# The first image's attention energies computed inside the mixture-of-experts stage

### Which function is being tuned?

```python
x = x + _L0_conv_ref(_ln_c(x), ...)
t = t + _L0_ffn_ref(_ln_t(t), ...)              # MoE: 8 experts in 4 pairs, and a shared one
x = x + _L1_conv_ref(_ln_c(x), Wq, Wk, Wv, gamma)
t = t + _L1_ffn_ref(_ln_t(t), ...)

def _L1_conv_ref(x, Wq, Wk, Wv, gamma):         # N = 576 positions of an image
    q = jnp.einsum('bhwc,cd->bhwd', x, Wq).reshape(B, N, -1)
    k = jnp.einsum('bhwc,cd->bhwd', x, Wk).reshape(B, N, -1)
    v = jnp.einsum('bhwc,cd->bhwd', x, Wv).reshape(B, N, C)
    energy = jnp.einsum('bid,bjd->bij', k, q)
    attn = jax.nn.softmax(energy, axis=-1)
    out = jnp.einsum('bij,bjc->bic', attn, v)
    return gamma * out.reshape(B, H, W, C)
```

### Which lines change?

Image 0's energies are cut into ten halves of one matmul each (128 rows by 288 columns) that stand between the MoE's units 46 to 58, seven in bank 4 and three in bank 7, the bank through which `back` brings the MoE's results to the residual. VectorE takes each half's maximum right after it, and after unit 59 joins the halves' maxima with two small reductions. Image 0's row of maxima is transposed between the last two down products, and ScalarE's copy of it stands in the MoE's instruction order. Turn -1 is gone: its transposes follow the MoE directly, and the last chunk's way back and its residual move to block 1 of turn 0. So that Q and K of image 0 are there by unit 46, the statistics, normalisation, transposes and projections of the first two images start 2 units earlier on the whole, and the DMAs of their Q and K one chunk earlier.

```diff
@@ -794,8 +796,19 @@
-        STATS_AT, RSTD_AT, NORM_AT = (22, 37), (26, 42), (30, 48)
-        FIRST_T, FIRST_QK = (34, 36, 38), (40, 42, 44, 46)
+        STATS_AT, RSTD_AT, NORM_AT = (20, 37), (25, 42), (28, 46)
+        FIRST_T, FIRST_QK = (32, 34, 36), (38, 40, 42, 44)
+        FIRST_E = ((46, 4), (47, 7), (48, 4), (50, 4), (52, 4), (52, 7), (54, 4), (56, 4), (57, 7), (58, 4))
+        JB = [(k * P, min(P, SS - k * P)) for k in range(NB_SS)]
+        def energy_halves(u):
+            return [j for j, (at, _) in enumerate(FIRST_E) if at == u]
+        def halves_in(b, u):
+            return max((j + 1 for j, (at, b_) in enumerate(FIRST_E) if b_ == b and at < u), default=0)
         FILLS, QK_FILLS = 27, 15
         def rows_to(sp, n):
...
@@ -848,6 +861,11 @@
                 for c in range(4, CHUNKS):
                     sp.wait_ge(t_ok, (NB2 - 1) * (c - 1))
                     spread(sp, c)
+                    if c in (CHUNKS - 3, CHUNKS - 2):
+                        n = c - CHUNKS + 3
+                        sp.wait_ge(k0, QK_FILLS)
+                        sp.wait_ge(sth, 2 * (n + 1))
+                        rows_to(sp, n)
                     for k in range(4 * (c - 4), min(4 * (c - 3), SLOTS // (SR * 12))):
                         sp.dma_start(slots[k * SR * 12:(k + 1) * SR * 12, :].rearrange("(p t) c -> p t c", t=12),
                                      zrow[:SR]).then_inc(zf4, 16)
...
@@ -855,11 +873,6 @@
                         first = SLOTS + (c - 8) * P * 12
                         sp.dma_start(slots[first:first + P * 12, :].rearrange("(p t) c -> p t c", t=12),
                                      zrow).then_inc(zf4, 16)
-                    if c >= CHUNKS - 2:
-                        n = c - CHUNKS + 2
-                        sp.wait_ge(k0, QK_FILLS)
-                        sp.wait_ge(sth, 2 * (n + 1))
-                        rows_to(sp, n)
                 sp.wait_ge(zf4, 16 * ZFILLS)
         def moe_tensor(pe):
...
@@ -910,11 +923,32 @@
                     nc.tensor.matmul(o, gu_w[0][:, w], lT[:, at], start=False, stop=False)
                     nc.tensor.matmul(o, gu_w[1][:, w], hT[:, at], start=False, stop=True).then_inc(qkh, 1)
+                def first_energy(j):
+                    u, b = FIRST_E[j]
+                    k, h = divmod(j, 2)
+                    if j == 0:
+                        pe.wait_ge(qk_in[0], 32)
+                        pe.wait_ge(sth, 4)
+                    if halves_in(b, u):
+                        pe.wait_ge(eh_mx, halves_in(b, u))
+                    if b == 7:
+                        pe.wait_ge(R_ok, u // NB2 - 1)
+                    nc.tensor.matmul(bank[b][:, :HALF], K[0][:, k * P:(k + 1) * P], Q[0][:, h * HALF:(h + 1) * HALF],
+                                     start=True, stop=True).then_inc(eh_ps, 1)
+                def first_row():
+                    pe.wait_ge(mx0, 1)
+                    for k, (i0, _) in enumerate(JB):
+                        last = nc.tensor.transpose(psum[1][:, i0:i0 + P], mx[0][:, k:k + P], ident)
+                    last.then_inc(mT, 1)
                 def back(c):
                     pe.wait_ge(yS, c + 1)
                     if c:
                         pe.wait_ge(R_ok, c)
+                    if c < CHUNKS - 1 and halves_in(7, NB2 * (c + 1) + LAG + 1):
+                        pe.wait_ge(eh_mx, halves_in(7, NB2 * (c + 1) + LAG + 1))
                     for t in range(3):
                         last = nc.tensor.transpose(bank[7][:, t * P:(t + 1) * P], y4[c % 2][:, t * P:(t + 1) * P], ident)
                     last.then_inc(zt, 1)
...
@@ -932,6 +966,10 @@
                         first_transposes(FIRST_T.index(u))
                     if u in FIRST_QK:
                         first_qk(*divmod(FIRST_QK.index(u), 2))
+                    for j in energy_halves(u):
+                        first_energy(j)
+                    if u == UNITS + 1:
+                        first_row()
                 return back
         def moe_scalar(act):
...
@@ -967,6 +1005,9 @@
                         act.wait_ge(qkh, j + 1)
                         nc.scalar.activation(sH[j // 2][:, j % 2 * HALF:(j % 2 + 1) * HALF], bank[4][:, :HALF], ACT.Copy,
                                              scale=konst[:, K_SGN:K_SGN + 1]).then_inc(shh, 1)
+                    if u == UNITS + 1:
+                        act.wait_ge(mT, 1)
+                        nc.scalar.activation(K[0][64:65, :SS], psum[1][0:1, :SS], ACT.Copy).then_inc(mH, 1)
                     c, k = divmod(u - LAG + 1, NB2)
                     if k == 0 and c >= 1:
                         channels(c - 1)
...
@@ -1017,6 +1058,20 @@
                     at = slice(h * HALF, (h + 1) * HALF)
                     nc.vector.scalar_tensor_tensor(sQK[n][:, at], bank[4][:, :HALF], konst[:, K_SGN + 1:K_SGN + 2],
                                                    sH[n][:, at].bitcast(F32), ALU.mult, ALU.subtract).then_inc(sth, 1)
+                def first_maximum(j):
+                    k, h = divmod(j, 2)
+                    dve.wait_ge(eh_ps, j + 1)
+                    nc.vector.tensor_reduce(half_mx[:, k, h:h + 1], bank[FIRST_E[j][1]][:, :HALF], AX.X,
+                                            ALU.max).then_inc(eh_mx, 1)
+                def first_maxima():
+                    dve.wait_ge(eh_mx, len(FIRST_E))
+                    dve.wait_ge(k0, FILLS)
+                    m = JB[-1][1]
+                    nc.vector.tensor_reduce(mx[0][:, :NB_SS - 1], half_mx[:, :NB_SS - 1, :], AX.X, ALU.max)
+                    nc.vector.tensor_reduce(mx[0][:m, NB_SS - 1:NB_SS], half_mx[:m, NB_SS - 1, :], AX.X,
+                                            ALU.max).then_inc(mx0, 1)
                 f = Steps(dve, dve5)
                 for u in range(UNITS + 1):
...
@@ -1034,6 +1089,10 @@
                         first_low(FIRST_T.index(u))
                     if u in FIRST_QK:
                         first_stack(*divmod(FIRST_QK.index(u), 2))
+                    for j in energy_halves(u):
+                        first_maximum(j)
+                    if u == UNITS - 1:
+                        first_maxima()
                     if u == UNITS - 7:
                         nc.vector.tensor_copy(tri[:], konst[:, K_TRI:K_TRI + P]).then_inc(k6, 1)
                         nc.vector.tensor_copy(ones[:], konst[:, K_ONE:K_ONE + P]).then_inc(k6, 1)
...
@@ -1296,10 +1350,10 @@
                 def maximum(n, k):
                     m = JB[k][1]
-                    dve.wait_ge(e_ps, NB_SS * n + k + 1)
+                    dve.wait_ge(e_ps, NB_SS * (n - 1) + k + 1)
                     if k == 0 and n >= 2:
                         dve.wait_ge(mT, n - 1)
-                    nc.vector.tensor_reduce(mx[n % 2][:m, k:k + 1], halves(psum[e_pair(n, k)], m), AX.XY,
+                    nc.vector.tensor_reduce(mx[n % 2][:m, k:k + 1], halves(psum[1], m), AX.XY,
                                             ALU.max).then_inc(mx_ok, 1)
                 def stack(n):
...
@@ -1448,14 +1502,15 @@
                 d.base = BEFORE * NORM_STEPS
                 residual = moe_vector(dve)
-                dve.wait_ge(k0, FILLS)
-                for n in range(-1, B):
+                low_row(0)
+                low_halves(-1)
+                for n in range(B):
                     stats = n + 2 if n in (0, 1) else behind(n, 3)
                     for k in range(NB_SS):
                         if 0 <= n + 1 < B:
                             maximum(n + 1, k)
-                        if n == -1 and k == 1:
+                        if n == 0 and k == 1:
                             residual(CHUNKS - 1)
                         if k == 0 and 0 <= n < B - 2:
                             stack(n + 2)
...
@@ -1633,7 +1688,8 @@
                     nc.scalar.activation(route("lx", g), route("lx", g), ACT.Exp).then_inc(ex6, 1)
                 moe_scalar(act)
-                for n in range(-1, B):
+                high_halves(-1)
+                for n in range(B):
                     g = behind(n, 4)
                     for k in range(NB_SS):
                         if 0 <= n < B:
...
@@ -1789,19 +1845,16 @@
                 def energies(n, k):
-                    if k and n:
-                        pe.wait_ge(mx_ok, NB_SS * n + k)
-                    elif k >= 2:
-                        pe.wait_ge(mx_ok, k - 1)
-                    elif k == 0:
+                    if k:
+                        pe.wait_ge(mx_ok, NB_SS * (n - 1) + k)
+                    else:
                         pe.wait_ge(qk_in[n % 2], 32 * (n // 2 + 1))
                         if n >= 3:
                             pe.wait_ge(no_max, 16 * (n - 2))
-                        if n:
-                            pe.wait_ge(mL, n)
+                        pe.wait_ge(mL, n)
                     i0 = JB[k][0]
                     for h in range(2):
```

(20 more changed lines are left out.)

### What did one profiled run look like?

The page is one execution under the profiler, slowest core; times in us unless marked ns, Lnnn a source line. Parts: engine busy times, 40 slices in busy tenths (PEclk is TensorE's granted clock), DMA queues, the critical chain, the costliest instruction groups (busy, mean ns, idle before and its releaser), DMA issues.

```text
span 424.4 us, 6350 instructions
## 1 busy us (share of the span) xinstructions
PE 357.6 (84%) x2077; PEld 304.5 (72%) x2077; DVE 276.3 (65%) x894; ACT 152.6 (36%) x327; POOL 172.0 (41%) x188
## 2 busy tenths in 40 slices
PE   5966776986999999999879999997898873999870
PEld 5966775974788788888569999997898641983420
DVE  5836894862334756765664868675766686359996
ACT  2221163436233324433344554854653610430000
POOL 5760051000677865665104560101064763007773
PEclk9999999999999999999955999999999788899995
DMA  8940430004538835473010111110010112951335
GB/s 182 274 148 5 99 131 2 2 0 108 130 75 294 226 76 151 148 205 75 1 28 2 37 35 38 37 29 7 2 38 20 37 45 90 322 215 43 107 87 154
DMA packets 29454, 39.29 MB, mean 93 GB/s; under 512 B 4504, under 2 KB 24793, under 8 KB 29150
## 3 DMA queue, kind: packets, MB, share of 16 engines
q1 hardware_dynamic: 24910, 32.05, 27.7%
q0 software_dynamic: 1728, 3.54, 2.7%
q10 hardware_dynamic: 2784, 3.29, 2.2%
HBM read 22.92 MB, written 12.93 MB: 84 GB/s over the span
## 4 chain that ended last, share of the span: by engine, by line
PE 46%; POOL 10%; DVE 8%; DMA 5%; issue 4%; ACT 4%; POOLq 0%; SPq 0%; DVEq 0%; ACTq 0%
PE ps L892 8%; PE ps L1836 6%; POOL xn L1250 4%; PE ps L868 4%; PE ps L869 4%; PE ps L870 4%; PE ps L1982 3%; PE ps L1804 3%; DVE mx L1302 2%; PE ps L1816 2%; POOL wide L1250 2%; POOL slots L1218 2%; POOL xe_all L824 2%; PE ps L1823 1%; PE ps L1994 1%
## 5 line engine op out<-in xcount | busy, mean ns | idle before, releaser
L824 POOL TENSOR_TENSOR xe_all<-wide,wstage 128x384 f32<-128x384 f32 x48 | 48.4, 1010 | 70.4 <-DMA wide<-combine_w 38.1
L984 DVE TENSOR_TENSOR xe_all<-ps,xe_all 128x384 f32<-128x384 f32 x48 | 26.7, 556 | 48.5 <-POOL xe_all L824 48.4
L159 POOL TENSOR_TENSOR rstd<-sm,neg_half 128x9 f32<-128x9 f32 x10 | 18.1, 1806 | 97.1 <-DVE sm L153 72.8
L946 ACT ACTIVATE wstage<-ps 128x384 f32<-128x384 f32 (+1 forms) x60 | 29.4, 490 | 65.8 <-PE ps L870 65.8
L868 PE MATMUL ps<-wide,gu_w 128*128 128x384 f32 x108 | 49.6, 459 | 3.0 <-DVE xe_all L984 1.5
L1836 PE MATMUL ps<-V,wide 128*128 128x129 f32 x400 | 52.1, 279 | 0.0
L1836 PEld LDWEIGHTS ps<-V,wide 128*128 128x128 f32 x400 | 49.1, 194 | 0.1
L892 PE MATMUL ps<-xe_all,wd 128*128 128x384 f32 x120 | 48.1, 485 | 0.0
L1880 PE MATMUL ps<-ew,xTd 128*128 128x512 f32 x72 | 37.5, 658 | 3.6 <-DVE R L1546 3.5
L1302 DVE TENSOR_REDUCE mx<-ps 128x1 f32<-128x576 f32 (+1 forms) x40 | 29.8, 749 | 14.5 <-PE ps L1804 14.4
L1546 DVE SCALAR_TENSOR_TENSOR R<-ps,dense_w,R 128x128 f32<-128x128 f32 x144 | 38.3, 341 | 1.2 <-PE ps L1880 1.1
(11 more groups left out here) (260 smaller groups left out, 777.6 us busy)
## 6 DMA issues: line engine op xcount, KB each, us to landing
wide<-combine_w SPq DMA_DIRECT2D x24, 384.0 KB, 5.5
slots<-xe_all SPq DMA_DIRECT2D x7, 768.0 KB, 7.1
xe_all<-slots SPq DMA_DIRECT2D x16, 192.0 KB, 4.0
slots<-wide ACTq DMA_DIRECT2D x16, 192.0 KB, 2.8
xall<-in_x SPq DMA_DIRECT2D x8, 288.0 KB, 6.0
out<-R SPq DMA_DIRECT2D x9, 192.0 KB, 2.2
Q<-sQK SPq DMA_DIRECT2D x8, 144.0 KB, 2.4
K<-sQK SPq DMA_DIRECT2D x8, 144.0 KB, 2.5
```

The costliest lines, as they stand in the source:

```text
L824: nc.gpsimd.tensor_tensor(t4[v % 2], cB[c % 2][:, u % NB2, :], s4[u % 2], ALU.mult).then_inc(t_ok, 1)
```

### How long did it take before?

| | before |
|---|---|
| median of 3 runs | 427.61 us (426.77 to 427.80) |
| profiled execution | 426.19 us, span 424.4 us |
| PE busy | 357.6 us (84%), 2077 matmuls |
| DVE busy | 276.3 us (65%) |
| ACT busy | 152.6 us (36%) |
| mean granted TensorE clock | 0.946 |
| row maxima (L1302, DVE, 128x576) x40 | 29.8 us, mean 749 ns |
| energies (L1804, PE) x80 | 21.9 us, idle before them 4.4 us |

### What did the forecast say?

TensorE was taken to bound the kernel up to the MoE's end. Saving 7.29 - 1.4 - 0.56 - 1.0 = 4.3 us, 0.8 lost, clock about even, about 4 us left: 423.7 us, 8 times in 10 between 420.5 and 427.2.

### What happened to the run time?

The edit saved 1.5% of the run time.

The changed kernel takes 421.33 us (median of 4 runs, 419.36 to 422.52) against 427.19 us for the kernel before on the same chip; the ratio is 0.9854 with a 95% interval of 0.9815 to 0.9894. On a second chip it took 420.24 against 426.46 us, ratio 0.9860 (0.9807 to 0.9913). So it is about 6 us faster, 2 us more than predicted, and inside the predicted range.

What follows compares the result with a forecast made beforehand.

Steps and rivals of the forecast that it cites:

- TensorE is full in the MoE: Up to the MoE's end: TensorE has no slack, busy all 9.00 us of 190 to 199 at clock 1.00.
- the ten halves of image 0's energies add 1.4 us: In the MoE: two energy matmuls take 0.28 us, so ten lengthen it by 1.4 us; maxima fit VectorE's idle third.
- the transposes of the row of maxima 0.56 us: In the MoE: transposing image 0's row of maxima on TensorE takes 0.56 us at the full clock.
- Image 1's first energies come 4.3 us sooner: From the MoE to turn 0: 7.29 us off the path, less 1.4, 0.56 and 1.0 us, saves 4.3 us.
- 1.0 us that stay behind it: After the last down product: six transposes, 0.7 us, and the end of the row's 1.4 us, about 1.0 us.
- 0.8 us are lost again: In turn 0: the last chunk's way back, and image 2's projection perhaps waiting for copies of the transposes, lose 0.8 us.
- a little to the loss: Clock in turns 0 and 1: gain and loss set equal, leaning slightly to loss; about 4 us of saving remain.
- Gain and loss by the clock are equal: Turns 0 and 1: some 1 us gained by full-clock first products, set against a later fall that may last into turn 1.
- TensorE's half clock costs a half where it is busy throughout: In turn 1, TensorE busy 8.80 of 9.00 us: every microsecond at half clock costs a half.
- The way to slower: MoE and turn 1: halves hold TensorE up 0.5 us ten times, low clock moves to turn 1: about 429.5 us; slower 0.11.

Runs made afterwards that it cites:

- VectorE's new order in turn 0: Changed kernel, second block's maxima ahead of stacking image 2's Q and K, last residual and statistics later: 417.90 us; in the kernel before, without the residual, 424.81 us.
- two small edits more: Changed kernel with VectorE's new order in turn 0, plus halves' maxima ahead of normalisations and turn 0's moments behind the row's low part: 416.71 us, ratio 0.9782.

### Why was the prediction right, and where its size was off?

The changed kernel takes 421.3 us where 423.7 was predicted (range 420.5 to 427.2), against 427.2 us before. The main cause of the gain is in two parts. A stage in which image 0's energies and their maxima took turns (turn -1) was taken off the way from the MoE to the first image's attention (turn 0); that is worth about 3.2 us net by the traces (2.3 us by the medians) when TensorE's clock is held up in both kernels by matmuls that nobody reads, put into its waits. And TensorE's stretch at half clock behind the MoE shrank from 20.5 to 6.8 us, worth another 2.8 us by the traces (about 3.5 by the medians). The parts are known to about a microsecond each.

- *TensorE is full in the MoE, so the ten halves of image 0's energies add 1.4 us and the transposes of the row of maxima 0.56 us there.* Right. TensorE is still busy 9.00 of 9.00 us from 190 to 199, each half takes 0.13 to 0.14 us of the chain, the row 0.55 us, and the MoE's last down product ends 2.12 us later. One wait of 0.40 us for a half's maximum came on top; with the maxima ahead of the normalisations in VectorE's order it went, and the MoE ended 0.4 us sooner.
- *Image 1's first energies come 4.3 us sooner (7.29 us of turn -1, less 1.4 and 0.56 us in the MoE and 1.0 us that stay behind it).* Right: 4.23 us (214.73 to 210.50); 2.12 us went to the MoE and 0.94 us stayed behind it. The transposes of the row between the last two downs let ScalarE's 0.64 us and part of VectorE's 0.75 us run beside the last down and the next transposes. With the row behind the last down the way to the next image's turn (turn 1) was 0.5 us longer.
- *In turn 0 0.8 us are lost again to the last chunk's way back and to a wait for copies of the transposes.* Nearly: the projection of image 2 waited 0.31 us, and VectorE's residual took 0.46 us of the chain. That makes 4.3 - 0.8 = 3.5 us before the clock, and with the clock held in both kernels the trace gives 3.2. The prediction then wrote that about 4 us remain, though it had set the clock "a little to the loss": by its own terms at most 3.5 us remain, or 424.1 us, and the half microsecond that brought it nearer to the result is a slip.
- *Gain and loss by the clock are equal, since the clock falls later and may stay low into turn 1.* This is the term that was mis-sized: set to about nothing, it measured 2.8 us. That the total still came within 2.4 us is owed to the chain's terms. The clock did fall later (at 218.3 and not at 211.1), and turn 0's waits for VectorE set it off, as foreseen: with these waits filled, or with VectorE's work in turn 0 put in another order, it did not fall there. But it did not stay low into turn 1: it was back at 225.1, ahead of turn 1's first energies. The prediction took the stretch to keep its length and only move. It did not, because the old one had two causes one after the other. In the kernel before, the stretch became 10.2 us when only turn -1's waits were filled with matmuls that nobody reads, and 3.4 us when only VectorE's order in turn 0 was changed. When the waits of both turns were filled, it was gone, and the kernel before took 421.1 us, within the noise as little as the changed one.
- *TensorE's half clock costs a half where it is busy throughout.* In the kernel before the 20.5 us cost 5.4 us, a quarter; the chain of waits runs through TensorE for 13.6 of them and through VectorE and ScalarE for 6.4. The Trainium skill (TensorE: Matmul & The Clock Gate, Terms) puts the penalty at the throttled time times one less the clock's share; that would be an estimate of 10.2 us here, and the measurement decides. For the changed kernel the rule gives 3.4 us, and 2.6 were measured, in a stretch where TensorE is busy 6.44 of 6.80 us. What it would have cost in turn 1 was not seen, since the clock was back before.
- *The way to slower: each half holds TensorE up for VectorE's maximum, 0.5 us ten times, and the low clock moves into turn 1.* Neither came: TensorE was held up once in ten, for 0.40 us.

The earlier schedule of the first two images, which came with the change, is not the cause: alone it gave a ratio of 0.9986 (0.9950 to 1.0022).

What stays open: shorter ways to turn 1 did not always show in full in the time. VectorE's new order in turn 0, put into the kernel before, shortened the way by 5.9 us and the median by 1.1. In its trace the clock fell twice more, at 287.2 and 294.0 us, for 3.4 us each, and the way from turn 1's first energies to the first scatter on GpSimd (`slots<-xn,sidx`) was 80.99 us instead of 78.06: 2.9 us of the 5.9 were lost there. The two kernels' own traces have no such falls. How often they came in the executions without a trace, and why the medians of some variants lie 1 to 3 us above what their traces explain, stays open.

### What carries over to other kernels?

Price a stage that is taken off the chain twice: by its own time, and by what TensorE's waits in it do to the clock of the stage behind. To part the two, fill TensorE's waits with matmuls that nobody reads, in both kernels: the difference that is left is the chain's, and the rest the clock's. Where such a fill makes the kernel faster, look for the order of work on the other engines that removes the wait itself: in the changed kernel VectorE's new order in turn 0 brought the way from the MoE to turn 1 to 12.13 us and the fill to 13.53 (417.9 and 418.7 us, on two chips, with intervals that overlap), and with two small edits more the kernel came to about 417 us. In the kernel before the order alone gave 1.1 us by the median and the fill 6.0. And follow the clock to the end of the kernel: a few microseconds saved in one place can be lost where it falls again.

### What did the runs show of the hardware?

- The granted clock fell to 0.50 after stretches in which no wait of TensorE was longer than 2.1 us: at 211.1 before (TensorE busy 2.72 of 3.70 us), at 218.3 after (1.63 of 4.60 us, then 1.00 of 1.00). With VectorE's new order in turn 0 it did not fall there, where TensorE worked 3.75 of 4.60 us. The Trainium skill says of it "the default state is throttled, and activity releases the throttle" (TensorE: Matmul & The Clock Gate, What's actually happening); the traces agree in that it rose again behind stretches of work, such as 7.74 of 8.10, 6.44 of 6.80 and 3.18 of 3.50 us.
- The same work does not always get the same clock. The first row is the changed kernel, which stayed at 1.00 behind this stretch; the second is the same place with VectorE's new order in turn 0, where the clock fell at 282.8 (stretch, length, busy us of PE, PEld, DVE, ACT and POOL, PEclk, DMA share, GB/s):

```profile
283.00:287.00 4.00, 2.91 (x27) 2.70 (x26) 3.41 (x15) 2.56 (x7) 0.00 (x0) 1.00 0.00 0
```

```profile
279.00:283.00 4.00, 2.92 (x26) 2.71 (x25) 3.40 (x15) 2.56 (x7) 0.00 (x0) 0.98 0.00 0
```

- One program does not get one clock: in two profiled executions of the changed kernel the low stretch behind the MoE was 6.8 and 10.2 us, and the way from the MoE to turn 1 16.12 and 16.77 us.
- A fall of 3.4 us near 290 us cost 1.3 to 1.5 us (78.04 to 78.32 us from turn 1's first energies to the first scatter on GpSimd without one, 79.33 with one, 80.75 to 81.01 with two).
- In eight of the thirteen traces, those of the kernels before and after not among them, the clock was also at 0.50 for 55 to 65 us in one piece between 41 and 108 us. In the three of them that have the old kernel's MoE its last down product ended at 207.57 to 209.38 us, against 207.44 in the kernel before; the ways from the MoE to turn 1 above leave this out.
